# Cross attention: the value projection in matmuls of 128 keys by all channels, sorted by head and block in ScalarE's copy

**Trace summary.** The page is one execution under the profiler, slowest core; times in us unless marked ns, Lnnn a source line. Parts: engine busy times, 40 slices in busy tenths (PEclk is TensorE's granted clock), DMA queues, the critical chain, the costliest instruction groups (busy, mean ns, idle before and its releaser), DMA issues. The chain is left out here.

```text
span 852.4 us, 32095 instructions
## 1 busy us (share of the span) xinstructions
PE 786.8 (92%) x13706; PEld 653.6 (77%) x13706; DVE 511.4 (60%) x1088; ACT 424.9 (50%) x841; POOL 317.6 (37%) x393
## 2 busy tenths in 40 slices
PE   4799999999999887999999999996999999999996
PEld 4788887888888565777777777773888998998894
DVE  5477777778886683666666666651563463453342
ACT  2645453554454345877777777863422321421320
POOL 2253233442333431522422422313443643552462
PEclk9899999999999898999999999999899999999999
DMA  7102102023101014123223223220501210220110
GB/s 273 48 2 76 52 26 74 3 77 111 52 27 38 27 55 160 63 80 105 62 84 101 62 81 104 87 87 17 198 29 47 74 51 23 74 74 0 50 50 25
DMA packets 31454, 58.07 MB, mean 68 GB/s; under 512 B 3872, under 2 KB 4128, under 8 KB 31392
## 3 DMA queue, kind: packets, MB, share of 16 engines
q1 hardware_dynamic: 31392, 57.18, 20.0%
HBM read 44.59 MB, written 12.58 MB: 67 GB/s over the span
## 5 line engine op out<-in xcount | busy, mean ns | idle before, releaser
L287 POOL TENSOR_TENSOR a_stage<-a_stage,a_rs 128x512 f32<-128x512 f32 x64 | 65.7, 1044 | 114.8 <-DVE a_rs L468 114.6
L997 DVE TENSOR_REDUCE b_mx<-bank 128x8 f32<-128x384 f32 x128 | 67.8, 550 | 34.7 <-PE bank L1127 34.7
L931 ACT ACTIVATE b_probT<-bank 128x512 f32<-128x512 f32 x128 | 66.9, 604 | 42.1 <-PE bank L1142 42.0
L1473 ACT ACTIVATE c_relu<-bank 128x256 f32<-128x256 f32 x64 | 24.3, 380 | 100.6 <-PE bank L119 100.6
L119 PE MATMUL bank<-c_xT_hi,e_up_hi 128*128 128x256 f32 x256 | 72.4, 283 | 1.5 <-DVE c_xT_lo L1528 1.5
L871 POOL TENSOR_TENSOR b_kmask<-b_k_flat,b_place_of 128x1024 f32<-128x1024 f32 x32 | 60.0, 1896 | 33.4 <-PE bank L1127 33.4
L119 PE MATMUL bank<-c_xT_lo,e_up_hi 128*128 128x256 f32 x256 | 72.2, 282 | 0.0
L119 PE MATMUL bank<-c_xT_hi,e_up_lo 128*128 128x256 f32 x256 | 72.1, 282 | 0.0
L1001 DVE TENSOR_TENSOR b_prob<-bank,b_mx 128x384 f32<-128x384 f32 x128 | 67.5, 548 | 0.0
L1142 PE MATMUL bank<-ident,b_prob 128*128 128x128 f32 x512 | 66.5, 286 | 0.1
L341 ACT ACTIVATE a_stage<-a_stage 128x512 f32<-128x512 f32 x64 | 40.1, 630 | 51.8 <-DVE a_stage L460 51.6
(11 more groups left out here) (201 smaller groups left out, 2162.8 us busy)
## 6 DMA issues: line engine op xcount, KB each, us to landing
a_xin<-in_x SPq DMA_DIRECT2D x8, 512.0 KB, 4.0
a_xres<-in_x SPq DMA_DIRECT2D x16, 256.0 KB, 3.4
after_attention<-a_yo SPq DMA_DIRECT2D x16, 256.0 KB, 2.1
b_xin<-after_attention SPq DMA_DIRECT2D x16, 256.0 KB, 2.7
b_xres<-after_attention SPq DMA_DIRECT2D x16, 256.0 KB, 3.3
b_cin<-in_ctx SPq DMA_DIRECT2D x16, 256.0 KB, 2.6
b_cin_v<-in_ctx SPq DMA_DIRECT2D x16, 256.0 KB, 2.8
after_window<-b_yo SPq DMA_DIRECT2D x16, 256.0 KB, 2.9
```

The costliest lines, as they stand in the source:

```text
L287: pool.tensor_tensor(prob[:, r], prob[:, r], rs[:, r].unsqueeze(2).to_broadcast([P, GH, SEQ]), ALU.mult).then_inc(prob_ready, 1)
L931: act.activation(probT[:, r], work.tile(u)[:].rearrange("p (g t) -> p g t", t=P), ACT.Copy)\
L997: dve.tensor_reduce(mx[:, r, :], scores_of(r), AX_X, ALU.max).then_inc(mx_ready, 1)
```

**Old kernel.**

- time, median of 3 runs: 849.53 us (849.37 to 850.82)
- profiled execution: own time, span: 854.11 us, 852.4 us
- PE, busy share of the span: 92%, 786.8 us
- DVE, ACT, POOL, busy share of the span: 60%, 50%, 37%
- 420 to 500 us, in the cross attention: PE, DVE, ACT, POOL busy: 76.40, 53.63, 60.91, 24.46 us of 80
- granted TensorE clock from 420 to 500 us: 1.00
- ACT, L1473, reads 128x256 from PSUM: 380 ns, mean of 64
- ACT, L920, reads 64x512 from PSUM: 603 ns, mean of 49
- PE idle before the scores at L1115, at 460.66 us and at 476.61 us: 0.68 and 0.63 us, "issue"

**Task.**

```python
x = x + _L0_xattn_ref(_layernorm(x, axis=-1), ctx_4096, Wq, bq, Wk, bk, Wv, bv, Wo, bo)

def _L0_xattn_ref(x, cond, Wq, bq, Wk, bk, Wv, bv, Wo, bo):      # 8 heads, window 16
    q, k, v = pointwise(Wq, bq, x), pointwise(Wk, bk, cond), pointwise(Wv, bv, cond)   # W @ t + b
    k = jnp.pad(k, ((0, 0), (0, 0), (8, 7)))
    v = jnp.pad(v, ((0, 0), (0, 0), (8, 7)))
    idx = jnp.arange(T)[:, None] + jnp.arange(16)[None, :]
    k_win, v_win = k[:, :, idx].reshape(B, H, hd, T, 16), v[:, :, idx].reshape(B, H, hd, T, 16)
    attn = softmax(einsum('bhdt,bhdtw->bhtw', q.reshape(B, H, hd, T), k_win) * scale)
    return pointwise(Wo, bo, einsum('bhtw,bhdtw->bhdt', attn, v_win).reshape(B, C, T))
```

**Change tried.** A value tile is now four pieces of 128 columns. Each piece is one product of 128 keys (a stretch of `cin_v` that starts at a multiple of 32) and all 128 channel columns of both sequences. Its two halves of the partitions are two blocks that lie 64 keys apart. ACT copies each half of the tile twice, once for the even and once for the odd heads, so four copies a tile instead of two, each of 64 partitions by 256 elements. The blocks of `vaug` are ordered anew, and `attend` picks them by the new order. The term that takes the bias away outside of the sequence is one product of the same shape at each end of the sequence, and its left side `outside` is 128 wide instead of 64.

```diff
-    outside = sb("outside", [P, 2, KROWS])
+    outside = sb("outside", [P, 2, P])
...
-                pool.memset(outside[:, 1, PADL + QB:KROWS], -1.0).then_inc(outside_ready, 1)
+                pool.memset(outside[:, 1, P - QB + PADL:P], -1.0).then_inc(outside_ready, 1)
...
         def v_out(m, h):
...
-            blocks = slice(h * 8, h * 8 + 8)
-            for e in range(2):
-                keys = slice(e * KROWS, (e + 1) * KROWS)
-                ins = act.activation(vaug[keys, blocks, :, e * XHD:(e + 1) * XHD],
-                                     work.tile(u)[keys, :].rearrange("p (b g d) -> p b g d", b=8, d=XHD), ACT.Copy)
+
+            for v in range(2):
+                for e in range(2):
+                    ins = act.activation(vaug[e * KROWS:(e + 1) * KROWS, v * 8 + h * 4:v * 8 + h * 4 + 4, :,
+                                              e * XHD:(e + 1) * XHD],
+                                         work.tile(u)[v * KROWS:(v + 1) * KROWS, :].rearrange(
+                                             "p (b g e d) -> p b g e d", b=4, e=2, d=XHD)[:, :, :, e, :], ACT.Copy)
...
         def values(m, h):
...
-            w = w_two["v"].rearrange("p (g e d) -> p e g d", e=2, d=XHD)
-            minus_bias = bv_diag[:].rearrange("p (g e d) -> p e g d", e=2, d=XHD)
-            for blk in range(h * 8, h * 8 + 8):
-                edge = {0: 0, DIM // QB - 1: 1}.get(blk)
-                at = (blk % 8) * KROWS
-                for e in range(2):
-                    ins = pe.matmul(work.tile(u)[e * KROWS:(e + 1) * KROWS, at:at + KROWS],
-                                    cin_v[:, blk * QB:blk * QB + KROWS], w[:, e], start=True, stop=edge is None)
-                if edge is not None:
-                    for e in range(2):
-                        ins = pe.matmul(work.tile(u)[e * KROWS:(e + 1) * KROWS, at:at + KROWS],
-                                        outside[:, edge, :], minus_bias[:, e], start=False, stop=True)
+            for n in range(4):
+
+                at = (2 * h + n // 2) * P + n % 2 * QB
+                edge = {0: 0, DIM - P + QB: 1}.get(at)
+                ins = pe.matmul(work.tile(u)[:, n * P:(n + 1) * P], cin_v[:, at:at + P], w_two["v"],
+                                start=True, stop=edge is None)
+                if edge is not None:
+                    ins = pe.matmul(work.tile(u)[:, n * P:(n + 1) * P], outside[:, edge, :], bv_diag[:],
+                                    start=False, stop=True)
...
         def attend(m, p):
...
-                        blk = (2 * p + s) * 4 + j
+                        blk = j // 2 * 8 + (2 * p + s) * 2 + j % 2
```

**Forecast.** The prediction took TensorE to bound the cross attention; 3.2 us from shorter value tiles plus 1.4 us from the form change made 4.6 us, rounded down to 4, giving 845.5 us, range 841.5 to 850.0.

**After the run.** Change in run time: -0.48%.

| | before | after |
|---|---|---|
| median of 20 runs | 850.17 us (846.74 to 855.96) | 846.24 us (842.41 to 851.10) |
| ratio | | 0.9952, 95% interval 0.9935 to 0.9968 |
| profiled execution: own time, span | 854.11, 852.4 us | 844.81, 843.1 us |
| instructions | 32,095 | 30,495 |
| steady slot of the cross attention, mean of 12 | 15.98 us | 15.78 us |

The kernel is 0.48% faster: 3.9 us between the medians, 4.1 us by the ratio. Its time is inside the predicted range. Their mean repeats to 0.02 us in a second profile of either kernel. A slot is counted from one second scores to the next, and makes two value tiles: the first between the key matmul and an `attend`, the second between the query matmul and the output projection.

The account below looks back on a forecast made before the run.

Parts of the forecast that it names:

- TensorE limits, and what it saves shortens the slot: Cross attention: TensorE is busy 76.40 of 80 us, so its savings shorten the 16 us slot unless another engine becomes late.
- The tile shrinks from 1.20 to 1.10 us, twice a slot: Value tiles: 10 whole-array instructions replace 36 half-array ones, saving 0.10 us a tile, 3.2 us over 32 tiles.
- The change of the array's form costs 0.09 us at the tile, and half of it would be saved: Between key matmul and first value matmul: some 0.09 us may be the form change; half counted, 1.4 us over 32 tiles.
- ACT's longer copies fall into idle time, and no new wait arises: Value tile copies: four take about 1.5 us against 1.22 for two; the 0.3 us falls into 1.57 us of idle time.
- The 128-wide weight load is hidden under 128 columns: New value tile matmuls: fp32 weight loads hide under 128 moving columns, so a tile takes about 1.10 us.
- the way to end slower: Value tile: weight loads not hidden, 150 ns an instruction, 1.50 us a tile, kernel about 859 us; chance of slower 0.12.

**Why the time came out as predicted, and which steps did not.**

The prediction was 845.5 us, and the measured medians are 846.24 us after and 850.17 before, ratio 0.9952 (0.9935 to 0.9968): a gain of 3.9 us between the medians, 4.1 by the ratio, where 4 were forecast. The main cause is that TensorE, which limits the cross attention, needs 0.20 us less in each steady slot, one pass of its loop (15.98 to 15.78 us), some 3.2 us over 16 slots if all save alike. Each slot makes two value tiles: the first stands between the key matmul and `attend`, whose matmuls use 32 columns of the array, and the second between the query matmul and the output projection, which use the whole array. The gain lies in the second tile and its neighbours. With that tile alone in the new form a slot took 15.72 us, 0.27 us less than before. The first tile gave 0.06 to 0.07 us of it back, because TensorE waited there for the load of its input.

Point by point:

- *TensorE limits, and what it saves shortens the slot.* Right. With the values load also moved forward a slot fell by 0.39 us to 15.59, with no other engine's wait in its place.
- *The tile shrinks from 1.20 to 1.10 us, twice a slot.* Right for the second tile (1.11 us), wrong for the first. The first took 1.31 us in the change and 1.20 with its input in time. Of the 1.20, ten instructions at 0.11 us are 1.11, and about 0.10 is the step to the narrow columns of `attend`, which follows it at once; the output projection pays this step too (0.95 us ahead of `attend`, where the key and query matmuls of the same size take 0.86 ahead of a whole-array tile). Before, the same 1.20 us held 36 instructions at 33 ns, and nothing was left of such a step. So this tile never had 0.10 us to save.
- *The change of the array's form costs 0.09 us at the tile, and half of it would be saved.* The mechanism was right and its size too small. The whole 0.09 us fell away ahead of the second tile (query matmul 0.95 to 0.86 us), and ahead of the first too once its input was in time, and 0.10 us behind it, between the tile and the output projection (1.06 to 0.95 us), which the prediction did not count. The weight loads show it: the first weights of the half-array tile were loaded together with its first matmul (both at 472.45), those of the whole-array tile 0.43 us ahead of it, under the matmul before. The Trainium skill, "TensorEngine Tiling (Array Packing)", Key Properties, has the rule: "Changing tiling mode (not just tile) drains the TensorE"; the trace agrees for changes from and to the whole array, at 0.09 to 0.10 us each, but shows none for the change from the half array to `attend`'s narrow columns. In "TensorE: Matmul & The Clock Gate", Architectural detail, the Trainium skill says that the queue of TensorE can pull a weight load ahead of matmuls in flight; the load at 466.11 us, ahead of the matmul at 466.54, agrees. Whether the price is a drain or only the weight load that is not covered, the rows do not separate: with no change of form, a late weight load cost 0.10 us as well.
- *ACT's longer copies fall into idle time, and no new wait arises.* This step failed. The copies took 1.56 to 1.58 us a tile, near the estimated 1.5, and the copy out of PSUM looked at did keep its slack (1.33 us). But that slack stands behind the first tile's copies. The layer norm's output comes straight behind the second tile's, with no idle time before it, SyncE issues the next x rows only after it, and the next values input only after those. That issue had been 3.43 us ahead of the first tile and was now 2.72 us, with 2.7 us (median) until the data land. TensorE then waited for it in 11 of 12 steady slots: 0.06 us on average ahead of the tile, and 0.10 us in its first piece, whose weights could no longer be loaded early. With the load issued ahead of the x rows the kernel took 843.13 us, ratio 0.9890 (0.9860 to 0.9919), and the slot 15.59 us. With two copies a tile instead of four, the lead was 3.07 us and a slot took 15.65 us, with three slots late. Copies and TensorE's own shortening share the loss of 0.71 us about equally.
- *The 128-wide weight load is hidden under 128 columns* (the way to end slower was that it is not, at 150 ns an instruction). It is hidden: 111 ns an instruction, as the transposes have.

The sum was 4.6 us, rounded to 4, and made of 3.2 for the tiles and 1.4 for the form. What the slots show is 16 times 0.28 or 0.29 for the second tile and its neighbours, about 4.6 us, and 16 times -0.08 for the first tile and the key matmul, -1.3 us. That the total came so near is in part luck: a form change counted too low and a wait not counted at all cancel in part, and something came on top. In two profiles of each kernel the start of the cross attention, up to the third slot, took 53.4 and 50.7 us before, 47.9 and 48.6 after; at most 0.6 us of that is what the slots' own saving would give in it. The rest is idle time and the clock. TensorE stood idle there for 9.0 and 8.1 us before, 6.1 and 8.3 after, and its mean granted clock was 0.90 and 0.93 before, 0.96 and 1.00 after: in the kernel before the clock fell to 0.50 during one idle stretch of about 4 us, and sixteen transposes then took 3.67 us instead of 1.97. In both profiles of either kernel the stretches that nothing in the profile ends stand at the same instructions of TensorE, and the change moved them. It has 832 fewer matmul instructions, and 32,095 - 30,495 = 1,600 fewer instructions in all. With only the second tile new, 416 matmul instructions fewer, the start took 49.3 us, in between, in one profile. Why TensorE stands idle there, and whether a shorter program is what makes it less, stays open. The timed interval, 2.7 to 5.5 us of gain, does not tell how much of it the medians hold beside the slots' 3.2.

**What to carry to other kernels.**

A matmul group in half-array columns that stands between two whole-array groups cost about 0.1 us on each side beyond its own length here, so look at the neighbours' start-to-start times, and convert first the groups whose two neighbours have the same form. When the limiting engine gets faster and another one slower, follow each load back to what lets it be issued, in the queue's order: slack in the engine's own idle time says nothing of a load that queues behind that engine's output. A load that needs nothing but a free buffer is best issued ahead of one that waits for a result; here this alone was worth as much again per slot as the change.

**What the runs showed of the hardware that was not expected.**

- A weight load that had to wait for its data cost twice: the wait itself, and 0.10 us in the first fp32 piece of 128 columns (0.32 us instead of 0.22 from start to start), since it was not done ahead of time.
- Four ACT copies of 64x256 out of PSUM took 1.31 us when each half of the partitions was read in two runs of contiguous columns and written to the same partitions, and 1.56 to 1.58 us in the change's order, where every other group of 8 elements is read and half of the copies write to the other half of the partitions. The single copies are about as long in both (382 and 385 ns, median), so what differs is how far one overlaps the next. Which of the two differences does it was not tried.
- The half-array tile in fp32 was only 0.09 us slower than the whole array: 1.20 us for 18 pairs of 64 columns, against 1.11 us for ten instructions of 128. The gain of the whole array lay around the tile more than in it.
- TensorE's granted clock fell from 1.00 to 0.50 during an idle stretch of 3.75 and one of 4.29 us at the start of the cross attention. Sixteen 128x128 transposes behind it took 3.67 us instead of 1.97. So such a stretch cost more than its own length.
